# A ternary weight pass split by matrix and spread over the tiles of an attention stage

## The diff under test

Each matrix gets its own sum, scale and ternary pass. `mu` of the first matrix runs over tiles 5 to 13, and from then on `mu` of the second and `qu` of the first alternate; the second scale is formed at tile 25. One list of operations (`OPS`) says what each tile does, and a planner (`LOADS`) gives each load its buffer and the operation behind which it is issued. Thirteen units are kept from one pass to the other instead of fifteen. At the start each chunk of W1 is used for tiles 0, 1 and 2 as it lands, the casts of W1 are dealt out over VectorE, ScalarE and Pool anew, tiles 1 to 3 normalize into buffers of their own, and the filter's store and Toeplitz load are issued by ScalarE instead of SyncE. In a tile's work on Pool two clips stand ahead of the cast `pool_xb`. The transposed loads of the first two FFN windows are issued at tiles 31 and 32 instead of 19 and 20.

```diff
+SUM_AT = (13, 25)
+KEPT = {**{4 * j - 2: 8 + j for j in range(1, 8)}, 1: 17, 3: 18, 5: 19, 34: 17, 38: 18, 42: 19}
+def ops_of(p):
+    if p == 5:
+        return 3
+    return (6 if p in (7, 11, 15, 19) else 5 if p % 2 else 4) if 6 <= p < NT else 0
+def ordered_ops():
+    kept_last = lambda us: [u for u in us if u not in KEPT] + [u for u in us if u in KEPT]
+    mu = [("mu", u) for u in kept_last(range(0, 32)) + kept_last(range(32, 64))]
+    qu = [("qu", u) for u in range(NU)]
+    ops = []
+    for p in range(5, NT):
+        for i in range(ops_of(p)):
+            ahead = p > SUM_AT[0] and (p >= SUM_AT[1] - 1 or len(ops) % 2 == 1)
+            ops.append(qu.pop(0) if (ahead and qu) or not mu else mu.pop(0))
...
+def plan_loads():
...
+        after = max(after, used[slot], i - 9 if len(loads) >= RING else -1)
+        loads.append((i, slot, after))
...
     def sp(e):
         sp_x(e, 0)
         sp_x(e, 1)
-        w1_load(e, 0, 0)
         sp_x(e, 2)
-        for kc in range(2, KC, 2):
+        for kc in range(0, KC, 2):
             w1_load(e, 0, kc)
...
-            if p in (19, 20):
+            if p in (31, 32):
...
-                sp_win(e, p - 19)
+                sp_win(e, p - 31)
...
     def pool(e):
...
+        for p in range(5, NT):
+            clips = clip_ops(p)
+            for i in clips[:2]:
+                pool_clip(e, i)
+            if p + 2 < NT:
+                pool_xb(e, p + 2)
             if p + 3 < NT:
                 pool_rstd(e, p + 3)
-            if p + 2 < NT and p >= 5:
-                pool_xb(e, p + 2)
...
             if p + 2 < NT:
                 pool_n(e, p + 2)
-            for _, u in units[2:]:
-                pool_clip(e, u)
+            for i in clips[2:]:
+                pool_clip(e, i)
...
     def pe(e):
         e.wait_ge(d_id, 16)
         pe_tx(e, 0)
-        pe_w1(e, 0, 0, range(0, 5))
         pe_tx(e, 1)
...
+        pe_w1_chunk(e, 0, 0, 0)
+        pe_w1_chunk(e, 1, 0, 0)
         pe_tx(e, 2)
...
+        pe_w1_chunk(e, 2, 0, 0)
+        for kc in range(1, KC):
+            for p in range(3):
+                pe_w1_chunk(e, p, 0, kc)
+        for kc in range(KC):
+            for p in range(3):
+                pe_w1_chunk(e, p, 1, kc)
+            if kc == KC - 3:
+                pe_tx(e, 3)
...
+    def act_bg(e, i):
+        if OPS[i][0] == "mu":
+            act_mu(e, i)
+        else:
+            act_qu(e, i)
+        for n in loads_after(i - 1) if i else []:
...
+            bg_load(e, n)
...
     def act(e):
...
+        e.wait_ge(v_f, 1)
+        e.dma_start(out=scr_T.rearrange("(t c) -> t c", t=128), in_=Zs).then_inc(d_t1, 16)
         act_xT(e, 2)
+        act_w1(e, 2)
+        act_w1(e, 3)
         act_sig(e, 0, 0)
         act_b1_row(e, 0)
+        e.wait_ge(d_t1, 16)
+        e.dma_start(out=Tz[:, 0:NH * TW - 1],
+                    in_=scr_T[0:128 * (NH * TW - 1)].rearrange("(t c) -> t c", t=128)).then_inc(d_t2, 16)
```

More of the change, by code:

```diff
@@ L66 @@
 RING = 8
[L67 to L91, removed]
-def load_count(n):
-    return sum(load_slot(m) == load_slot(n) for m in range(n + 1))
@@ L99, in qu_load @@
[L99 to L119, removed]
@@ new lines, in ops_of @@
+def ops_of(p):
[11 more added lines that the diff above has]
+            ops.append(qu.pop(0) if (ahead and qu) or not mu else mu.pop(0))
+    assert not mu and not qu
+    return ops
@@ new lines, with done, last_unit @@
+OPS = ordered_ops()
+FIRST_OP = {p: sum(ops_of(t) for t in range(5, p)) for p in range(4, NT + 1)}
+def done(i, kind):
+    return sum(OPS[m][0] == kind for m in range(i + 1))
+def last_unit(slot):
+    return NU if slot < 4 else 4 * (slot + 8) - 2
+def plan_loads():
+    loads, used, after = [], {i: -1 for i in range(8 + 12)}, -1
+    for i, (kind, u) in enumerate(OPS):
+        if u in KEPT and kind == "qu":
+            used[KEPT[u]] = i
+            continue
+        if u in KEPT:
+            slot = KEPT[u]
+        else:
+            ok = [k for k in range(RING) if kind == "mu" or u < 32 or u <= last_unit(k)]
+            slot = min(ok, key=lambda k: used[k])
+        after = max(after, used[slot], i - 9 if len(loads) >= RING else -1)
+        loads.append((i, slot, after))
+        used[slot] = i if u not in KEPT else NU * 3
+    assert all(i - a >= 3 for i, _, a in loads if a >= 0)
+    return loads
@@ new lines, with load_of, loads_after, bg_ops @@
+LOADS = plan_loads()
+def load_of(i):
+    if OPS[i][0] == "qu" and OPS[i][1] in KEPT:
+        i = OPS.index(("mu", OPS[i][1]))
+    return [m for m, _, _ in LOADS].index(i)
+def load_count(n):
+    return sum(LOADS[m][1] == LOADS[n][1] for m in range(n + 1))
+def loads_after(i):
+    return [n for n, (_, _, a) in enumerate(LOADS) if a == i]
+def bg_ops(p):
+    return list(range(FIRST_OP[p], FIRST_OP[p] + ops_of(p))) if 5 <= p < NT else []
+def clip_ops(p):
+    def upto(t):
+        if t <= SUM_AT[0]:
+            return 0
+        n = done(FIRST_OP[t + 1] - 1, "qu") + CLIP_AHEAD
+        return min(n, NU // 2 if t <= SUM_AT[1] else NU)
+    qu = [i for i in range(len(OPS)) if OPS[i][0] == "qu"]
+    return qu[upto(p - 1):upto(p)]
@@ L137, in build_nc @@
+V_CASTS = ((0, 0), (0, 6), (1, 7))
+A_CASTS = ((0, 1), (0, 3), (0, 5), (0, 7), (1, 1), (1, 3), (1, 5))
+P_CASTS = ((0, 2), (0, 4), (1, 0), (1, 2), (1, 4), (1, 6))
 def build_nc():
@@ L323, in xnT_of, with n_of, xn_of @@
     def xnT_of(p):
+        if p == 3:
+            return xT3
         return xT2 if p == 2 else xnT[:, (p % 2) * D:(p % 2 + 1) * D]
+    def n_of(p):
+        return n3b if p == 3 else nbf[:, (p % 3) * D:(p % 3 + 1) * D]
+    def xn_of(p):
+        return W2f[:, (p - 1) * D:p * D] if 1 <= p <= 3 else xn[:]
     def w1_banks(p, s):
@@ L383, in sp_out, with cast_wait @@
         e.dma_start(out=out_h[t * 128:(t + 1) * 128, :], in_=ro[:, (t % 2) * D:(t % 2 + 1) * D]).then_inc(d_o[t % 2], 16)
+    def cast_wait(e, s, kc):
+        for sem_, casts in ((v_w1, V_CASTS), (a_w1, A_CASTS), (p_w1, P_CASTS)):
+            if (s, kc) in casts:
+                e.wait_ge(sem_, casts.index((s, kc)) + 1)
     def w2_load(e, kc):
[L386 to L389, removed]
+        cast_wait(e, 0, kc)
         e.dma_start(out=land[kc], in_=W2_h[kc * 128:(kc + 1) * 128, :]).then_inc(d_w2[kc], 16)
@@ L394, in sp @@
         sp_x(e, 1)
-        w1_load(e, 0, 0)
         sp_x(e, 2)
-        for kc in range(2, KC, 2):
+        for kc in range(0, KC, 2):
             w1_load(e, 0, kc)
-        for kc in range(KC - 2):
+        e.wait_ge(p_set, 4)
+        e.dma_start(out=scr_n[120:128, :], in_=zrow[0:8, :]).then_inc(d_z, 16)
+        for kc in range(4):
             w1_load(e, 1, kc)
         sp_x(e, 3)
-        for kc in range(KC - 2, KC):
+        for kc in range(4, KC):
             w1_load(e, 1, kc)
-        e.wait_ge(v_f, 1)
-        e.dma_start(out=scr_T.rearrange("(t c) -> t c", t=128), in_=Zs).then_inc(d_t1, 16)
         sp_x(e, 4)
[L407 to L410, removed]
         sp_x(e, 5)
@@ L477, in pool_n, with pool_w1, pool_clip @@
                         Alu.add, Alu.mult).then_inc(p_n, 1)
[L479 to L482, removed]
+    def pool_w1(e, n):
+        s, kc = P_CASTS[n]
+        e.wait_ge(d_w1[s][kc], 16)
+        e.tensor_copy(W1s[:, kc * E2:(kc + 1) * E2].rearrange("p (h c) -> p h c", h=2)[:, :, s * 512:(s + 1) * 512],
+                      land[s * KC + kc].rearrange("p (h c) -> p h c", h=2)).then_inc(p_w1, 1)
     def pool_w2(e, kc):
         e.wait_ge(d_w2[kc], 16)
+        if kc == 0:
+            e.wait_ge(v_n, 4)
         e.tensor_copy(W2s[:, kc * D:(kc + 1) * D], land[kc]).then_inc(p_w2, 1)
[L488 to L495, removed]
+    def pool_clip(e, i):
+        n, h = load_of(i), OPS[i][1] // 32
+        buf = slot_buf(LOADS[n][1])
+        if OPS[i][1] % 32 == 0:
+            e.wait_ge(v_qs, h + 1)
+        if OPS[i][1] in KEPT:
+            e.wait_ge(a_abs, done(OPS.index(("mu", OPS[i][1])), "mu"))
+        e.wait_ge(d_bg[LOADS[n][1]], 16 * load_count(n))
+        e.tensor_scalar(buf, buf, qsc[:, h:h + 1], qsc[:, 4 + h:5 + h], Alu.min, Alu.max).then_inc(p_cl, 1)
     def pool_xr(e, t):
@@ L514, in pool @@
         pool_xb(e, 2)
[L515 to L518, removed]
+        for n in range(4):
+            pool_w1(e, n)
         pool_rstd(e, 3)
         pool_xb(e, 3)
+        pool_w1(e, 4)
+        pool_w1(e, 5)
+        pool_rstd(e, 4)
+        pool_xb(e, 4)
+        for kc in range(2):
+            pool_w2(e, kc)
+        pool_rstd(e, 5)
+        pool_xb(e, 5)
+        pool_n(e, 5)
+        for kc in range(2, 4):
+            pool_w2(e, kc)
         e.dma_start(out=b2b[:], in_=b2b_h[:]).then_inc(d_cw, 16)
@@ L523, in pool @@
         e.dma_start(out=cbc[:], in_=cb_h[:]).then_inc(d_cw, 16)
[L524 to L527, removed]
+        for kc in range(4, 6):
             pool_w2(e, kc)
-        for p in range(3, NT):
-            if p + 2 < NT and p < 5:
-                pool_xb(e, p + 2)
[L532 to L536, removed]
```

(247 more changed lines are left out.)

134 lines of the change are left out of this document (63 added, 71 removed).

## What the kernel has to compute

```python
xn = _layernorm(x, axis=-1)                       # x: (4, 8192, 1024) float32
x = x + attn(xn, W1, b1, W2, b2, conv_shared_weight) + ffn(xn, w1, conv_w, conv_b, w2)

# attn
h = einsum('btd,de->bte', inputs, W1) + b1        # D = 1024 -> 2048
a, g = split(h, 2, axis=-1)
x = a * sigmoid(g)
w = softmax(conv_shared_weight, axis=-1)          # 16 heads, 15 taps
conv = depthwise convolution of x with w along the sequence
return einsum('btd,de->bte', conv, W2) + b2

# ffn: two of these, 1024 -> 4096 -> 1024, with a 3-tap convolution and SiLU between
def weight_quant(w):
    scale = 1.0 / clip(mean(abs(w)), 1e-05)       # one mean for the whole matrix
    return clip(round(w * scale), -1, 1) / scale
def bit_linear(x, w):                             # act_quant: 8 bits, one scale a row
    return einsum('bsd,hd->bsh', act_quant(x), weight_quant(w))
```

## Baseline

| | |
|---|---|
| time, median of 3 | 1380.44 us |
| the profiled execution's own time | 1384.38 us |
| its span (the slowest core; all cores 1371.0 to 1382.8) | 1382.8 us |
| busy TensorE, VectorE, ScalarE, Pool | 95%, 73%, 58%, 40% |
| moved by DMA | 177.83 MB |
| chain that ended last | TensorE 80%, DMA 7%, issue 4%, VectorE 4%, ScalarE 3% |

### One profiled run, no edit

The page is one execution under the profiler, slowest core; times in us unless marked ns, Lnnn a source line. Parts: engine busy times, 40 slices in busy tenths (PEclk is TensorE's granted clock), DMA queues, the critical chain, the costliest instruction groups (busy, mean ns, idle before and its releaser), DMA issues.

```text
span 1382.8 us, 28498 instructions; the slowest of 8 cores (1371.0 to 1382.8 us)
## 1 busy us (share of the span) xinstructions
PE 1313.2 (95%) x9067; PEld 801.0 (58%) x9067; DVE 1014.6 (73%) x1933; ACT 806.5 (58%) x1215; POOL 557.9 (40%) x369
## 2 busy tenths in 40 slices
PE   3799988999999879999999999999999999999998
PEld 1344444454445656666666666666666666666653
DVE  6656564766653788888888888888887888888873
ACT  2467676467776775555555555555555555555540
POOL 2353232576764023434324334244332433433335
PEclk8899999999999999999999999999999999999999
DMA  9999999459966112213222142122321233213213
GB/s 273 303 291 308 315 304 294 139 138 295 307 218 211 63 28 51 63 47 71 72 76 63 47 93 76 50 63 52 103 63 47 63 77 78 63 47 78 77 47 91
DMA packets 86130, 177.83 MB, mean 129 GB/s; under 512 B 40888, under 2 KB 41032, under 8 KB 85984
## 3 DMA queue, kind: packets, MB, share of 16 engines
q1 hardware_dynamic: 63376, 96.88, 22.1%
q10 hardware_dynamic: 17792, 61.77, 14.7%
q0 software_dynamic: 4816, 17.37, 7.8%
HBM read 124.28 MB, written 42.81 MB: 121 GB/s over the span
## 4 chain that ended last, share of the span: by engine, by line
PE 80%; DMA 7%; issue 4%; DVE 4%; ACT 3%; SPq 2%; ACTq 1%; POOL 1%; DVEq 0%; POOLq 0%
PE bk L678 31%; PE bk L696 16%; PE bk L698 8%; PE bT L698 8%; PE bk L608 5%; PE bk L610 5%; PE bk L661 3%; PE bk L662 2%; SPq L363 2%; PE bC L643 2%; DMA q<-fw1t 1%; DMA q<-fw2t 1%; DMA Tz<-scr_T 1%; DMA stg<-fw1t 1%; DMA scr_T<-stg 1%
## 5 line engine op out<-in xcount | busy, mean ns | idle before, releaser
L678 PE MATMUL bk<-nTw,q 128*128 128x258 bf16 x4096 | 496.0, 273 | 10.6 <-DVE y L1160 10.1
L874 ACT ACTIVATE tapA<-bk,cb_c,cw_c 128x256 f32<-128x256 f32 x512 | 287.8, 563 | 361.7 <-PE bk L678 313.8
L678 PEld LDWEIGHTS bk<-nTw,q 128*128 128x128 fp8e4 x4096 | 398.7, 98 | 111.5 <-issue 18.0
L696 PE MATMUL bk<-q,n2T 128*128 128x512 fp8e4 x1024 | 388.1, 379 | 2.0 <-DVE n2T L1210 1.9
L1153 DVE SCALAR_TENSOR_TENSOR tapA<-bk,cw_c,tapA 128x256 f32<-128x256 f32 x512 | 241.3, 480 | 149.6 <-ACT tapA L874 147.8
L561 POOL TENSOR_TENSOR qt<-h2a,s2b 128x1024 f32<-128x1024 f32 x64 | 157.3, 2464 | 331.7 <-DVE n2T L1210 179.8
L561 POOL TENSOR_TENSOR qt<-h2b,s2b 128x1024 f32<-128x1024 f32 x64 | 158.4, 2486 | 254.0 <-DVE n2T L1210 159.6
L1160 DVE SCALAR_TENSOR_TENSOR y<-bk,cw_c,tapA 128x256 f32<-128x256 f32 x512 | 222.1, 475 | 0.5
L608 PE MATMUL bk<-W1s,xnT 128*128 128x512 bf16 x512 | 199.1, 389 | 7.7 <-DVE W1s L1040 5.2
L610 PE MATMUL bk<-W1s,xnT 128*128 128x512 bf16 x512 | 198.6, 388 | 0.0
L698 PE MATMUL bk<-q,n2T 128*128 128x512 fp8e4 x512 | 194.0, 379 | 0.0
(11 more groups left out here) (111 smaller groups left out, 1403.7 us busy)
## 6 DMA issues: line engine op xcount, KB each, us to landing
stg<-fw2t ACTq DMA_DIRECT2D x40, 512.0 KB, 10.9
xr<-xin SPq DMA_DIRECT2D x33, 512.0 KB, 12.6
scr_r<-rt SPq DMA_DIRECT2D x32, 512.0 KB, 6.2
ro<-scr_r SPq DMA_DIRECT2D x32, 512.0 KB, 3.9
ro<-xin POOLq DMA_DIRECT2D x32, 512.0 KB, 5.8
out<-ro SPq DMA_DIRECT2D x32, 512.0 KB, 2.6
q<-fw1t ACTq DMA_DIRECT2D x31, 512.0 KB, 13.5
q<-fw2t ACTq DMA_DIRECT2D x24, 512.0 KB, 15.5
```

The source lines that it names most:

```text
L678: i = e.matmul(bank[:, 0:258], q1[:, kc * HID + hc * 128:kc * HID + (hc + 1) * 128], nTw[:, o:o + 258], start=(kc == 0), stop=(kc == KC - 1))
L696: e.matmul(b0[:, 0:512], lhs, q2[:, hc * D:hc * D + 512], start=(hc == 0), stop=(hc == HC - 1))
L874: e.activation(tapA[:, (k % 4) * WIN:(k % 4 + 1) * WIN], bank[:, 1:1 + WIN], Act.Identity, bias=cbc[:, hc:hc + 1], scale=cwc[:, hc * 3 + 1 ...
```

## Forecast, written ahead of the run

Attention was taken as TensorE-paced, 23.88 us per tile pair, with DMA close behind at 290 of 310 GB/s seen, and the filter binding the start. 1380.4 - 15 - 10 = 1355 us, range 1338 to 1378.

## Timing with the edit

The edit cost 0.65% of the run time.

The changed kernel took 1390.76 us, the median of 12 runs, against 1380.59 us for 12 runs of the kernel before beside it. The ratio is 1.0065 with a 95% interval of 1.0051 to 1.0078, so it is about 9 us slower.

The account below looks back on a forecast made before the run.

Parts of the forecast that it names:

- 15 us gained in the mean pass: Attention tiles after the first convolution: loads spread over 28 tiles cut the 22.8 us lost to 8, gaining 15 us.
- 10 us at the start: First convolution: Toeplitz load on ScalarE's queue and W1 chunks feeding three tiles bring tile 3 to about 54.5 us, 10 earlier.
- the FFN stage stays as it is: FFN stage, after the attention stage's first 445 us or so: claimed unchanged, with no term in the sum.
- the strongest way to the other side: All 28 tiles: DMA saturates, Pool and ScalarE stand at late loads, pairs lose 4 us each; 1404 us, no chance of its own.
- the clips on Pool would cost little: Attention stage: Pool clips, like the two scale sums, were said to cost little; no figure given.

## Looking back

### Why the prediction was wrong

The forecast was 1355 us, from 15 us gained in the mean pass and 10 us at the start. Measured was 1390.76 us beside 1380.59. Two terms came out far smaller than forecast, and a cost that was left out turned the small gain that remained into a loss.

**The step that turned the sign was left out.** The prediction said that the FFN stage stays as it is and put no price on moving the transposed loads of the first two FFN windows from tiles 19 and 20 to 31 and 32. That move is the main cause of the loss. There, on the slowest core, these loads land in 15.1 us and not 6.2, and the last weight loads beside them take 14.9 to 15.9 us. The last clips come late with those, ScalarE stands waiting for the clips with the last gate behind them in its order, and TensorE stands 8.4 us in front of the first FFN matmul, after which it runs at the lower clock for some us. From the transposes of tile 32 to the first FFN matmul the mean of the cores rose from 24.1 to 28.9 us, the FFN stage from 937.1 to 939.9 us: 7.6 us. With this move alone in the kernel before, the same two stretches took 28.8 and 939.4 us, and the kernel was 5 to 7 us slower. With plain loads at that place in the changed kernel, which leave out the transposition and so serve for the timing only, they took 24.0 and 937.6 us, and the kernel was 3 to 5 us faster than the one before; the lower figure is hardly clear of the noise.

**The mean pass: right mechanism, gain mis-sized.** Spreading the loads did help where they had been dense, 7.5 us in tiles 6 to 18 on the mean. Of the 15 us forecast for the whole middle, 3.7 were left, since tiles 18 to 32, which had run at TensorE's pace, now cost 3.8 us more. What was called the strongest way to the other side, Pool standing at late loads and holding up the next tile's transposes, was real, but on some cores and tiles only and not in all 28 tiles: in the profiled execution Pool waited 30.9 us for loads between 160 and 300 us on the slowest core, and TensorE 6.5 us behind it. That the clips on Pool would cost little did not hold for these tiles. With the clips put behind the cast, tiles 14 to 22 fell from 101.7 to 98.0 us on the mean, but the later tiles took back 4.6 us and the time did not move.

**The start: the lead came as forecast and was lost within two tiles.** The forecast was tile 3's convolution at about 54.5 us, 10 us earlier, still bound by the filter, and it counted these 10 us in full. The convolution began at 51.8 us on the mean of the cores, 12.6 us earlier, and the filter no longer bound it: the Toeplitz load had landed at 42.8 us. But at the transposes of tile 5 the lead was 8.1 us and at those of tile 6 1.4 us. The step that failed is taking the lead at one matmul for a gain of the kernel. The DMA engines are full for the first 60 us before and after, so the new order only trades one load for another: the last piece of W1 landed at 48.0 us (41.9 before), W2 at 66.6 (78.0 before), and the last of three constants (b2 and two of the FFN convolution) at 81.7 (66.7 before). Between the transposes of tiles 5 and 6 TensorE then waited 1.7 to 5.8 us for the first output sum, which waits for these three, and 0.5 to 1.6 us for casts of W2. With these constants loaded earlier, tiles 5 to 6 got 2.7 us shorter and the stretch up to tile 4 3.5 us longer.

**What stays open.** The changed kernel with plain window loads and the changed kernel itself lie 1.03 points apart in their ratios, about 14 us, where the two stretches explain 7.2. By the mean of the cores' spans over the timed runs the gap is about 11 us: the plain loads took 1374.5 beside 1380.1 us for the kernel before in the same set of runs, the changed kernel 1380.4 beside 1375.1 in an earlier set. The two were never timed side by side, and no run here tells the rest. The extra 2.0 us of tiles 28 to 32 were not isolated; on the slowest core TensorE was idle 2.2 us in them and waited longest, 1.1 us, for ScalarE's `convT`. That ScalarE is late there because of the clips is argued from the stretch's growth to 53.9 us when the clips came later.

### What to carry to other kernels

A lull in the DMA traffic may be in use. Before a stream is smoothed over a whole stage, list what else runs in its pauses, and price where that work goes then: here two loads of 544 KB cost 7.6 us at the end of the stage and about 10 us in its middle, and next to nothing in the old pause (tiles 18 to 28 of the kernel before took 120.9 us with them and 121.0 without). A tile that starts earlier is a gain only if what the next tiles need comes earlier too: 12.6 us of lead at the first convolution were 1.4 us two tiles on. A small operation that waits for a load should not stand in an engine's order in front of work that the busiest engine needs soon; but moving it behind only pays if its own consumer has time to spare.

### What the runs showed of the hardware

A transposed load is sensitive to what runs beside it. The same load landed in 6.2 to 6.6 us on the eight cores in a quiet stretch, in 8.9 to 15.1 us beside a few weight loads at the end of the stage, and in 15.8 to 34.1 us in the middle of the stream, where one issue held SyncE's queue for 8 to 24 us. A plain load of about the same size took 5.1 to 6.5 us in the place where the transposed one took up to 15.1, and its issue 0.3 to 0.4 us. The two transposed loads go with some 4,350 packets under 512 bytes (4,704 at the end of the stage with them, 358 with plain loads). Where TensorE had stood idle for 6.8 to 8.4 us, the clock was at 0.50 when the first FFN matmuls began; where it had stood 1.3 us, it fell to 0.53 within the next 6 us.
